# Feed-forward turns from 16-bit integers made by GpSimd, with rounding in three parts

**Trace summary.** One profiled execution on the slowest core, in us unless ns is written; L12 is line 12 of the kernel. 1 busy time (PEld: TensorE's weight loads), 2 busy tenths in 40 slices (PEclk: granted clock), 3 DMA queues, 4 the chain that ended last, 5 costly groups with the idle time before them and its releaser, 6 DMA issues.

```text
span 1219.7 us, 28942 instructions
## 1 busy us (share of the span) xinstructions
PE 1150.0 (94%) x10276; PEld 827.7 (68%) x10276; DVE 985.8 (81%) x2065; ACT 944.6 (77%) x2418; POOL 742.2 (61%) x518
## 2 busy tenths in 40 slices
PE   6588879999999999999999999999999799999997
PEld 2256657777777777777777777777776555555554
DVE  6967657888888898888888898888886568888885
ACT  2538787788888887888888887888887668888885
POOL 2486657777777787777777787777775122222221
PEclk9889889999999999999999999999999799999999
DMA  7033331221111212221111112221100101121110
GB/s 230 35 106 119 101 107 42 51 55 37 38 46 46 50 46 54 56 50 37 37 46 46 48 48 54 58 48 38 37 19 17 66 23 52 54 69 52 66 46 35
DMA packets 81437, 69.12 MB, mean 57 GB/s; under 512 B 48280, under 2 KB 62616, under 8 KB 81304
## 3 DMA queue, kind: packets, MB, share of 16 engines
q1 hardware_dynamic: 78520, 57.67, 17.3%
q10 hardware_dynamic: 2784, 9.71, 2.6%
HBM read 51.09 MB, written 16.25 MB: 55 GB/s over the span
## 4 chain that ended last, share of the span: by engine, by line
PE 83%; ACT 8%; DVE 3%; issue 2%; POOL 2%; DMA 1%; ACTq 0%; SPq 0%; DVEq 0%; POOLq 0%
PE PJ L669 31%; PE PT L806 12%; PE Z L1002 10%; PE Z L796 6%; PE CTX L821 6%; PE PJ L1026 5%; ACT Pb L1186 3%; PE CTX L839 3%; PE PJ L753 2%; PE PT L1015 2%; ACT PTs L1200 1%; POOL kr L529 1%; ACT RW L1084 1%; PE PJ L718 1%; PE CTX L1015 1%
## 5 line engine op out<-in xcount | busy, mean ns | idle before, releaser
L529 POOL TENSOR_TENSOR kr<-kvar,half 128x16 f32<-128x16 f32 (+1 forms) x96 | 318.6, 3319 | 74.1 <-DVE kvar L1537 66.7
L1186 ACT ACTIVATE Pb<-Z,nmax 100x345 f32<-100x345 f32 x512 | 279.3, 563 | 25.9 <-DVE SD L1565 22.8
L1570 DVE TENSOR_REDUCE nmax<-Z 100x2 f32<-100x690 f32 x256 | 221.5, 868 | 41.2 <-PE Z L796 41.2
L1200 ACT ACTIVATE PTs<-PT 128x400 f32<-128x400 f32 (+1 forms) x384 | 195.0, 508 | 65.7 <-PE PT L806 63.6
L806 PE MATMUL PT<-ident,Pb 100*128 100x100 f32 (+1 forms) x1536 | 208.2, 259 | 18.4 <-ACT PTs L1200 16.4
L806 PEld LDWEIGHTS PT<-ident,Pb 100*128 100x128 f32 (+1 forms) x1536 | 165.7, 149 | 74.0 <-issue 38.5
L1002 PE MATMUL Z<-W,XQT 128*128 128x512 fp8e4 (+1 forms) x600 | 127.4, 362 | 0.2 <-DVE WS L1845 0.2
L1186 ACT ACTIVATION_READ_ACCUMULATOR Pb<-Z,nmax 100x1 f32 x512 | 113.0, 221 | 0.0
L529 POOL TENSOR_TENSOR qr<-qvar,half 125x16 f32<-125x16 f32 x26 | 76.7, 2948 | 41.4 <-DVE qvar L1519 41.3
L1002 PEld LDWEIGHTS Z<-W,XQT 128*128 128x128 bf16 x600 | 58.5, 98 | 57.8 <-issue 1.7
L821 PE MATMUL CTX<-PTs,V 128*32 128x100 f32 (+1 forms) x3072 | 95.1, 257 | 0.0
(11 more groups left out here) (224 smaller groups left out, 3038.4 us busy)
## 6 DMA issues: line engine op xcount, KB each, us to landing
Yf<-yT SPq DMA_DIRECT2D x32, 361.0 KB, 3.5
XC<-x_scratch SPq DMA_DIRECT2D x25, 256.0 KB, 2.7
out<-OUT SPq DMA_DIRECT2D x25, 256.0 KB, 2.0
Xb<-x SPq DMA_DIRECT2D x25, 250.0 KB
x_scratch<-X SPq DMA_DIRECT2D x25, 250.0 KB
VB<-vd_scratch SPq DMA_DIRECT2D x256, 4.0 KB, 2.0
RW<-w1r ACTq DMA_DIRECT2D x4, 704.0 KB, 4.6
RW<-w2r ACTq DMA_DIRECT2D x4, 704.0 KB, 4.1
```

Of the source, the lines that this page charges most:

```text
L529: pool.tensor_tensor(dst, src, half[0:rows, 0:n], ALU.pow).then_inc(ready, 1)
L1186: act.activation(Pb[0:S1, g % 2, j, :], S[j][0:S1, 0:MAIN], ACT.Exp, bias=nmax[:, h:h + 1], accum_out=rsum[b[1] % 2][:, h:h + 1]).then_inc ...
L1200: act.activation(PTs[CH * (g % 2) + c][0:ROWS[c], :], PT[0:ROWS[c], 0:GROUP * S1], ACT.Copy).then_inc(pt_copied, 1)
L1570: dve.tensor_reduce(nmax[:, h:h + 2], Z[0:S1, 2 * i:2 * i + 2, 0:MAIN], X, ALU.max, negate=True).then_inc(s_max, 1)
```

**Timings so far.**

| | before |
|---|---|
| median of 3 runs | 1223.16 us (1221.94 to 1223.54) |
| profiled execution: its time, its span | 1221.55 us, 1219.7 us |
| TensorE / VectorE / ScalarE / GpSimd busy | 94% / 81% / 77% / 61% of the span |
| chain that ended last, by engine | PE 83%, ACT 8%, DVE 3%, issue 2%, POOL 2% |
| stretch 1100 to 1140 us: PE, DVE, ACT, POOL busy | 39.91, 34.02, 32.92, 11.06 us of 40 |
| the same stretch: granted clock | 1.00 |
| turns of ZQ (L1015), 128x128 f32, mean of one matmul / load | 280 ns / 141 ns in PT, 273 ns / 141 ns in CTX |

**Task.**

```python
def _ln(t): return (t - mean(t)) / sqrt(var(t) + eps)
x = x + _xattn(_ln(x), ctx, ...)          # 32 x 100 rows of 512, 16 heads, 361 context rows each
x = x + _ffn(_ln(x), w1, w2, w3)          # 3200 rows of 512, hidden width 1408

def _act_quant(x):
    scale = 127.0 / jnp.clip(jnp.max(jnp.abs(x), axis=-1, keepdims=True), EPS)
    return jnp.clip(jnp.round(x * scale), -128, 127) / scale
def _bitlinear(x, w):                     # w rounded to -1, 0, 1 times one scale
    xn = _rmsnorm(x)
    return _act_quant(xn) @ _weight_quant(w).T
def _ffn(x):
    return _bitlinear(silu(_bitlinear(x, w1)) * _bitlinear(x, w2), w3)
```

**Change tried.** Before, TZ and ZQ were turned as 32-bit numbers with MAGIC still in them, and ScalarE took MAGIC off while copying out of PSUM. Now GpSimd takes MAGIC off first and writes 16-bit tiles TI and ZI (whole_t, and whole_z in three parts); TensorE turns those with an ordinary product with the 16-bit unit matrix; ScalarE's copies add nothing. ScalarE rounds ZQ in three parts of 512, 512 and 384 columns, each with a signal of its own. The loop over tiles 5 to 20 is written out, and some semaphores of the set-up are shared.

```diff
@@ -173,6 +173,9 @@
 
         WS = sb("WS", [P, 2, HID])
         ZQ = sb("ZQ", [P, 2, HID])
+        ZI = sb("ZI", [P, HID], BF16)
+        TI = sb("TI", [P, QD], BF16)
+        unit = sb("unit", [P, P], BF16)
         XC = [sb(f"XC{i}", [P, QD]) for i in range(8)]
         OUT = [sb(f"OUT{i}", [P, QD]) for i in range(2)]
         TN, TZ, Tsq = (sb(n, [P, QD])[:, :] for n in ("TN", "TZ", "Tsq"))
...
@@ -356,11 +360,8 @@
 
         def tsteps(eng, body):
 
-            for k in range(1, 5):
+            for k in range(1, NT - 4):
                 body((0, k), True, True, True)
-            with eng.Fori(0, (NT - 9) // 8) as i:
-                for k in range(8):
-                    body((i, 5 + k), True, True, True)
             body((0, NT - 4), False, True, True)
             body((0, NT - 3), False, True, True)
             body((0, NT - 2), False, False, True)
@@ -639,8 +640,25 @@
                                    factor(e, WEIGHED_RMS, 2), ALU.mult).then_inc(back_done, 1)
 
 
+            def whole_t(t):
+
+                pool.wait_ge(t_quant, tnum(t) + 1)
+                need(pool, t_turned, tnum(t))
+                pool.tensor_scalar(TI[:, :], TZ, MAGIC, None, ALU.subtract).then_inc(t_whole, 1)
+
+            def whole_z(t, n):
+                r = slice(NOFF[n], NOFF[n] + NCOL[n])
+                pool.wait_ge(z_rounded, 3 * tnum(t) + n + 1)
+                need(pool, h_turned, 3 * tnum(t) + n - 2)
+                pool.tensor_scalar(ZI[:, r], ZQ[:, t[1] % 2, r], MAGIC, None, ALU.subtract).then_inc(z_whole, 1)
+
             def tbody(t, loads, prepares, projects):
                 back(shift(t, 1))
+                if not final(t):
+                    whole_t(shift(t, 1))
+                if projects:
+                    for n in range(3):
+                        whole_z(shift(t, -1), n)
                 if prepares:
                     t_rsqrt(shift(t, 2))
                 roots(shift(t, 2))
@@ -649,12 +667,15 @@
             t_rsqrt((0, 0))
             roots((0, 0))
             back((0, 0))
+            whole_t((0, 0))
             t_rsqrt((0, 1))
             roots((0, 1))
             last_steps(body)
             tbody((0, 0), True, True, False)
             tsteps(pool, tbody)
             back((0, NT + 1))
+            for n in range(3):
+                whole_z((0, NT - 1), n)
 
 
         @block.tensor
...
@@ -970,7 +991,7 @@
 
 
             def turn_t(t):
-                pe.wait_ge(t_quant, tnum(t) + 1)
+                pe.wait_ge(t_whole, tnum(t) + 1)
                 if at(t, 0):
                     pe.wait_ge(p_exp, H * BATCH)
                     pe.wait_ge(s_dca, NG * BATCH)
@@ -982,7 +1003,7 @@
                     pe.wait_ge(x1_ready, TILES)
                     pe.wait_ge(ctx_copied, BATCH)
                 for c in range(QC):
-                    mm = pe.transpose(turned_bank(t)[:, c * P:c * P + P], TZ[:, c * P:c * P + P], ident[:, :])
+                    mm = pe.matmul(turned_bank(t)[:, c * P:c * P + P], TI[:, c * P:c * P + P], unit[:, :], start=True, stop=True)
                 mm.then_inc(t_turned, 1)
 
             def ups(t, n):
@@ -1005,14 +1026,14 @@
 
             def turn_h(t, n):
                 T = tnum(t)
+                pe.wait_ge(z_whole, 3 * T + n + 1)
                 if n == 0:
-                    pe.wait_ge(z_rounded, T + 1)
                     need(pe, h_ready, 3 * T)
                 elif n == 2:
                     pe.wait_ge(h_ready, 3 * T + 1)
                 for c in range(TURN[n]):
                     k = 4 * n + c
-                    mm = pe.transpose(TB[n % 2][:, c * P:c * P + P], ZQ[:, t[1] % 2, k * P:k * P + P], ident[:, :])
+                    mm = pe.matmul(TB[n % 2][:, c * P:c * P + P], ZI[:, k * P:k * P + P], unit[:, :], start=True, stop=True)
                 mm.then_inc(h_turned, 1)
 
             def down(t, n):
...
@@ -1351,7 +1372,7 @@
                 T, k = tnum(t), t[1] % 2
                 act.wait_ge(t_turned, T + 1)
                 need(act, up_done, 3 * (T - 1))
-                act.activation(XQT[k], turned_bank(t)[:, :], ACT.Copy, bias=-MAGIC).then_inc(t_ready, 1)
+                act.activation(XQT[k], turned_bank(t)[:, :], ACT.Copy).then_inc(t_ready, 1)
 
             def square_z(t, n):
                 k = t[1] % 4
@@ -1364,7 +1385,9 @@
 
                 k = t[1] % 4
                 act.wait_ge(factored, 3 * tnum(t) + 9)
-                act.activation(ZQ[:, k % 2, :], WS[:, k % 2, :], ACT.Copy, bias=MAGIC, scale=z_factor(t, QUANT)).then_inc(z_rounded, 1)
+                for n in range(3):
+                    r = slice(NOFF[n], NOFF[n] + NCOL[n])
+                    act.activation(ZQ[:, k % 2, r], WS[:, k % 2, r], ACT.Copy, bias=MAGIC, scale=z_factor(t, QUANT)).then_inc(z_rounded, 1)
 
             def swish(t, n):
                 T = tnum(t)
@@ -1381,7 +1404,7 @@
                 if n == 0:
                     need(act, y_done, T)
                 w = TURN[n] * P
-                act.activation(HQT[:, 4 * n * P:4 * n * P + w], TB[n % 2][:, 0:w], ACT.Copy, bias=-MAGIC).then_inc(h_ready, 1)
+                act.activation(HQT[:, 4 * n * P:4 * n * P + w], TB[n % 2][:, 0:w], ACT.Copy).then_inc(h_ready, 1)
 
             def tbody(t, loads, prepares, projects):
                 prev, n = shift(t, -1), shift(t, 2)
...
@@ -1740,6 +1763,7 @@
                     high_ctx(prev)
                     if at(b, 31):
                         t_stats((0, 0))
+                        dve.tensor_copy(unit[:, :], ident[:, :])
                         dve.wait_ge(t_bn, 1)
                         t_moments((0, 0))
                 if query(next1):
...
@@ -1832,7 +1856,7 @@
             def t_quantise(t):
                 T = tnum(t)
                 dve.wait_ge(factored, 3 * T + 3)
-                need(dve, t_turned, T)
+                need(dve, t_whole, T)
 
                 dve.tensor_scalar(TZ, TN, t_factor(t, QUANT), MAGIC, ALU.mult, ALU.add).then_inc(t_quant, 1)
```

More of the change, by code:

```diff
@@ L200, in build @@
         step_done = sem("step_done")
-        dca_ready, k_ready, q_ready, v_ready, o_ready, bv_ready, bo_done, bo_ready = (
-            sem(n) for n in ("dca_ready", "k_ready", "q_ready", "v_ready", "o_ready", "bv_ready", "bo_done", "bo_ready"))
+        k_ready, q_ready, v_ready, o_ready, bv_folded, bo_ready = (
+            sem(n) for n in ("k_ready", "q_ready", "v_ready", "o_ready", "bv_folded", "bo_ready"))
         wk_centred, wq_summed, wq_centred, b_centred, wk_high, wq_high, wv_high, wo_high = (
@@ L233, in build @@
             sem(n) for n in ("r_rec", "r_spread", "rt_done", "ctx_normed", "ctx_high", "ctx_low", "o_done", "x1_ready"))
+        z_whole = sem("z_whole")
         t_loaded = [sem(f"t_loaded{i}") for i in range(8)]
@@ L238, in build @@
             sem(n) for n in ("mean_done", "root_done", "rms_done", "rms_weighed", "factored", "back_done", "z_rounded"))
-        t_bn, t_mv, t_var, t_rstd, t_normed, t_squared, t_largest, t_quant, t_turned, t_ready = (
-            sem("t_" + n) for n in ("bn", "mv", "var", "rstd", "normed", "squared", "largest", "quant", "turned", "ready"))
+        t_bn, t_mv, t_var, t_rstd, t_normed, t_squared, t_largest, t_quant, t_whole, t_turned, t_ready = (
+            sem("t_" + n) for n in ("bn", "mv", "var", "rstd", "normed", "squared", "largest", "quant", "whole", "turned", "ready"))
         gate_done, up_done, swish_done, z_done = (sem(n) for n in ("gate_done", "up_done", "swish_done", "z_done"))
@@ L678, in project_dca_k @@
                     pe.wait_ge(yd_loaded, 16)
-                    pe.wait_ge(dca_ready, 1)
+                    pe.wait_ge(wk_centred, 1)
                 for c in range(KC):
@@ L700, in fold_bias @@
             def fold_bias():
-                pe.wait_ge(bv_ready, 1)
+                pe.wait_ge(bv_folded, 1)
                 pe.wait_ge(wo_loaded, 16)
@@ L705, in fold_bias @@
                     mm = pe.matmul(CTX[:, :], BVX[:, c, :], wof[:, c, :], start=c == 0, stop=c == QC - 1)
-                mm.then_inc(bo_done, 1)
+                mm.then_inc(bv_folded, 1)
             def sum_wq():
@@ L1332, in body @@
                     softmax(prev, 8)
-            high_w(Wk, wkf, wk_centred, 1, wk_high)
+            high_w(Wk, wkf, wk_centred, 2, wk_high)
             square_dca(0)
@@ L1474, in spread_bias_v @@
                 dve.wait_ge(dk_biased, DT)
-                dve.tensor_copy(BVX, spread(bvs[:, :], P)).then_inc(bv_ready, 1)
+                dve.tensor_copy(BVX, spread(bvs[:, :], P)).then_inc(bv_folded, 1)
             def fold_bias():
-                dve.wait_ge(bo_done, 1)
+                dve.wait_ge(bv_folded, 2)
                 dve.tensor_tensor(Bo[:, :], CTX[:, :], Bo[:, :], ALU.add).then_inc(bo_ready, 1)
@@ L1775, in _ @@
             dve.wait_ge(wkd_loaded, 16)
-            centre(Wkd[:, :, :], KC, dca_ready)
+            centre(Wkd[:, :, :], KC, wk_centred, 1)
             dve.wait_ge(wk_loaded, 16)
-            centre(wkf[:, :, :], KC, wk_centred)
```

(1 more changed line is left out.)

**After the run.** The kernel now needs 7.3% more time.

| | before | changed |
|---|---|---|
| median | 1223.15 us (1221.94 to 1223.54, 4 runs) | 1311.92 us (1310.30 to 1312.18, 4 runs) |
| ratio | | 1.0725, 95% interval 1.0706 to 1.0743 |
| span of the profiled execution | 1219.7 us | 1310.0 us |
| one tile of the feed-forward | 9.02 us | 11.57 or 13.07 us |
| granted clock over the span | 0.976 | 0.951 |

The kernel is 88.8 us slower. The attention is unchanged (900 to 960 us: TensorE busy 55.99 us before and after). In the profiled executions the first rounding ZQ starts 6.4 us later (1000.78 instead of 994.37 us), and from the first to the last of the 25 roundings it takes 297.6 instead of 215.0 us. So nearly all of the loss lies in the feed-forward tiles, about 3.4 us each; ten neighbouring tiles from 1013.46 to 1139.38 us take 12.6 us on average.

The account below looks back on a forecast made before the run. A ScalarE loop as long as TensorE's chain was taken to bound the feed-forward; 0.12 us in each of 25 tiles (3 us) plus about 1 us for the first two tiles: 1223.2 + 4 = 1227 us, range 1218 to 1244.

Parts of the forecast that it names:

- TensorE only looks like the bound; a loop through ScalarE and the factors is as long: Feed-forward tile: TensorE's chain covers 99.7%, but a second loop from ZQ over ScalarE, VectorE and GpSimd is as long.
- Counting 0 for the saved TensorE time: Feed-forward turns: 15 at 109 ns falling to 60 ns save TensorE 0.7 us per tile, counted 0 since ScalarE's loop stays.
- Conversions in series; the second HQT copy, at 2.90 us before, can start 1.16 us + 3D after ZQ: Feed-forward tile: whole_t and two ZQ parts precede the second HQT copy, giving 3.1 us after ZQ, 0.2 us late.
- 0.08 us was taken off for a shorter rounding: ScalarE's ZQ rounding: 0.08 us less, leaving 0.12 us per tile, 3 us over 25 tiles.
- D is about 0.65 us: GpSimd's one-input conversion: estimated at 0.65 us, beside memset 0.52 us and two-input subtraction 1.21 us.
- The case of D = 1.21: GpSimd conversion as slow as the two-input subtraction: each tile 1.8 us longer, near 1268 us; held unlikely.
- the 0.2 us of the prediction: Second HQT copy on ScalarE: 0.2 us later than its earlier start of 2.90 us after ZQ.
- Rounding in three parts costs ScalarE nothing: ZQ rounding on ScalarE: three parts at 0.47 us pitch take about 1.3 us, against 1.38 us in one piece.

**Why the prediction was wrong.**

The kernel became 88.8 us slower (1223.15 to 1311.92 us) because GpSimd's conversions stand in series in the loop that sets the pace of the feed-forward. The loop runs from ZQ, where ScalarE rounds the product, over ScalarE's copies of the turned tiles out of PSUM (XQT, HQT), its squares and the factors to the next ZQ. Each conversion of 512 columns takes 1.49 us, and the second HQT copy, behind which ScalarE's later work stands, can start only behind three of them. With the conversions taken out, the rounding to whole numbers with them, and all else of the change kept, the kernel took 1230.7 us. By the runs the loss splits so:

| part | us | shown by |
|---|---|---|
| rounding in three parts | 7.6 | all of the change but the conversions, 1230.7 us, less 1223.15 us; the rounding in parts alone: 1230.1 us beside 1223.9 us |
| conversions in series, TensorE at full clock | 53.7 | changed kernel with idle TensorE filled, 1284.4 us, less 1230.7 us |
| TensorE's fallen clock behind the gaps | 27.5 | changed kernel, 1311.9 us, less 1284.4 us |

The split holds for this order of taking things out. In the changed kernel itself the rounding in parts costs next to nothing: ScalarE waits 0.86 us before each of the two HQT copies, more than the 0.37 us that the parts take, and the conversions alone account for the longer tile. This is read from the rows; no run had the conversions with the rounding in one piece.

- "TensorE only looks like the bound; a loop through ScalarE and the factors is as long": right. With the turns in 16-bit, 57 instead of 109 ns each, no conversions and the rounding in one piece, TensorE had 3.2 us less to do in 40 us, and the tile still took 9.02 us; the whole kernel took 1221.7 us against 1223.9. Counting 0 for the saved TensorE time was right in the steady tiles.
- "Conversions in series; the second HQT copy, at 2.90 us before, can start 1.16 us + 3D after ZQ", with D the time of one conversion: the formula was right. With the 1.45 us from one conversion to the next it gives 5.5 us, and the changed kernel shows 5.47 us, 2.57 us later than before. The full-clock tile grew by 2.56 us. One term of the sum did not belong there: 0.08 us was taken off for a shorter rounding, but once the copy waits for the conversions its start does not depend on when ScalarE is free.
- "D is about 0.65 us": this is the step that failed, by more than a factor of two. It was set between a memset (0.52 us) and a subtraction of two tiles (1.21 us), on the idea that one input costs less than two. The constant form measured 1.49 us for 512 columns. The case of D = 1.21, priced at 1268 us and called unlikely, was still too mild. At D = 1.45 the formula makes the copy 2.6 us late instead of the 0.2 us of the prediction, 25 x 2.6 = 65 us, near 1288 us; with products that kept TensorE's clock up the kernel took 1284.4 us.
- The fallen clock was not counted at all. Before, TensorE was busy 39.9 of 40 us and had a granted clock of 1.00. In the changed kernel it did only short turns between three waits, and in two tiles of three the granted clock then fell, in the tile looked at to 0.50, the lower of its levels (1.2 instead of 2.4 GHz), from 0.9 us after the last of these groups of turns began. Such a tile took 13.07 instead of 11.57 us. With products that compute nothing put into the gaps, the clock stayed at 1.00 through the feed-forward and 27.5 us came back.
- "Rounding in three parts costs ScalarE nothing": wrong, 0.37 us per tile (1.75 instead of 1.38 us), 6 us in the run with that alone (1230.1 us beside 1223.9 us). The price was taken from the copies XQT and HQT, 0.47 us apart; a 512-column part of the rounding, which has a scale for each row, held ScalarE 0.62 us. In the changed kernel this cost is hidden by the waits for the conversions.

The Trainium skill, "GPSIMD Engine Reference", section 4.1 "Engine selection", says that one-input elementwise work on GpSimd runs roughly at line rate and two-input work about twice as slowly as on VectorE. The measurement decides otherwise on the first here: subtracting a constant from 512 columns took GpSimd 1.49 us, where VectorE's operation on one tile of that size (TZ) took 0.49 us, and it took longer than subtracting a second tile (1.21 us) or one repeated column (1.04 us).

**What to carry to other kernels.**

Before moving a conversion to another engine, find the loop of the stage and count how many of the new instructions stand in series in it; multiply their price by that number, take off what the loop spends at that place anyway (here the copy started 2.90 us after ZQ without any conversion), and multiply by the number of tiles. Take the price from a row of the same form (operation, operands, scale), not from one with fewer inputs. If no such row exists, the range must hold the dear case. And where a dense TensorE stage would get gaps, price them twice: once as time, once as a possible fall of the clock behind them.

**What the runs showed of the hardware.**

- GpSimd, 128x512 elements: subtraction of a constant 1.49 us, with 16-bit and with 32-bit output alike; of a column repeated for each element 1.04 us (16-bit output); of a second tile 1.21 us (32-bit output). VectorE's work beside it shows no effect: all 25 conversions of TZ in the changed kernel lie within 2 ns (min, median, max ns), and the last three of ZQ, while VectorE stood idle for 8.50 us, took 4.08 us as in the steady tile at 1154.48:

```profile
L647 POOL TENSOR_SCALAR TI<-TZ x25: 1495/1496/1497, 974.5 to 1278.8; 128x512 bf16<-128x512 f32 x25
```

```profile
1299.16 4.08 POOL L653 TENSOR_SCALAR ZI<-ZQ 128x512 bf16<-128x512 f32 x3 [0.47 <-ACT ZQ L1390]
...
1306.82 0.75 DVE L1889 SCALAR_TENSOR_TENSOR OUT<-PJ,fs,XC 128x512 f32<-128x512 f32 x1 [8.50 <-PE PJ L1047]
```

- A 128x128 turn costs TensorE about 57 ns in 16-bit as a product with the unit matrix (four in 0.23 us) and 109 ns in 32-bit (four in 0.44 us), both at full clock.
- The clock fell in two of three like tiles: the stretch of turns had TensorE busy 0.80 us of 2.91 us in a tile where it fell and 0.79 us of 2.91 us in the next, where it did not. What decides between them stays open; that the idle gaps take part in it is shown by the run that filled them, where the granted clock was 1.00 from 980 to 1271 us.
